# Sixteen transpositions of the identity ahead, later weight loads held until W1 lands, and new filling and draining orders in a two-layer graph attention kernel

**Profile.** The page is one execution under the profiler, slowest core; times in us unless marked ns, Lnnn a source line. Parts: engine busy times, 40 slices in busy tenths (PEclk is TensorE's granted clock), DMA queues, the critical chain, the costliest instruction groups (busy, mean ns, idle before and its releaser), DMA issues.

```text
span 492.0 us, 14995 instructions
## 1 busy us (share of the span) xinstructions
PE 470.5 (96%) x3458; PEld 428.5 (87%) x3458; DVE 433.7 (88%) x1878; ACT 401.6 (82%) x1480; POOL 323.5 (66%) x492
## 2 busy tenths in 40 slices
PE   3899999999999999999999999999999999999984
PEld 3787788999999999999999999999999998989873
DVE  6599888899999999999999999999999999889864
ACT  4477978798888888888888888898888888888841
POOL 4168655677676776677767766767677667576651
PEclk9999999999999999999999999999999999999998
DMA  7111101031101111111011111110111111000003
GB/s 235 55 35 35 34 3 56 6 107 56 53 24 54 54 54 33 54 54 54 23 54 54 54 33 54 54 48 29 54 54 54 33 54 56 25 2 2 24 2 108
DMA packets 29026, 23.77 MB, mean 48 GB/s; under 512 B 1969, under 2 KB 28609, under 8 KB 28994
## 3 DMA queue, kind: packets, MB, share of 16 engines
q1 hardware_dynamic: 27344, 21.44, 14.1%
q10 hardware_dynamic: 1650, 1.97, 1.3%
HBM read 14.56 MB, written 8.39 MB: 47 GB/s over the span
## 4 chain that ended last, share of the span: by engine, by line
PE 87%; issue 4%; POOL 3%; DVE 3%; ACT 2%; DMA 1%; SPq 0%; POOLq 0%; DVEq 0%; ACTq 0%
PE pA L1152 11%; PE pY L1164 6%; PE pX L1123 6%; PE pY L1165 6%; PE pY L1166 6%; PE pX L1125 6%; PE pX L1124 6%; PE pC L1191 6%; PE pA L1145 5%; PE pF L1210 3%; PE pH L1104 3%; PE pF L1212 3%; PE pZ L1134 3%; PE pZ L1137 3%; PE pF L1211 3%
## 5 line engine op out<-in xcount | busy, mean ns | idle before, releaser
L347 POOL TENSOR_TENSOR h_lo<-h,h_hi 128x512 fp32r<-128x512 f32 x64 | 82.6, 1290 | 30.5 <-ACT h_hi L556 30.3
L503 ACT ACTIVATE L<-L,nmax 128x128 f32<-128x128 f32 x256 | 99.1, 392 | 1.7 <-issue 0.7
L363 POOL TENSOR_TENSOR P<-L,rsum 128x512 f32<-128x512 f32 x64 | 66.7, 1043 | 47.7 <-DVE rsum L854 47.7
L1164 PE MATMUL pY<-w_hi,h_hi 128*128 128x258 f32 x256 | 77.1, 301 | 0.5 <-POOL h_lo L347 0.5
L1165 PE MATMUL pY<-w_lo,h_hi 128*128 128x258 f32 x256 | 72.7, 284 | 0.0
L1166 PE MATMUL pY<-w_hi,h_lo 128*128 128x258 f32 x256 | 72.1, 282 | 0.0
L1152 PE MATMUL pA<-PT,xl 128*128 128x128 f32 x512 | 68.1, 277 | 0.3 <-ACT PT L511 0.3
L519 ACT ACTIVATE elu_e<-pA,minus_ones 128x512 f32<-128x512 f32 x64 | 43.9, 686 | 24.1 <-PE pA L1152 23.7
L1152 PEld LDWEIGHTS pA<-PT,xl 128*128 128x128 f32 x512 | 62.4, 192 | 1.1 <-ACT PT L511 0.9
L848 DVE CUSTOM_DVE_ANT_0 L<-pZ,L 128x128 f32<-128x128 f32 x256 | 58.8, 286 | 2.8 <-ACT L L498 1.9
L1123 PE MATMUL pX<-w_hi,hT_hi 128*128 128x512 f32 x128 | 54.7, 428 | 0.0
(11 more groups left out here) (158 smaller groups left out, 1575.1 us busy)
## 6 DMA issues: line engine op xcount, KB each, us to landing
x_all<-in_x SPq DMA_DIRECT2D x32, 256.0 KB, 2.8
out<-x_all SPq DMA_DIRECT2D x32, 256.0 KB, 2.2
adj_all<-in_adj SPq DMA_DIRECT2D x32, 128.0 KB, 2.6
x_all<-in_L_gnn_W ACTq DMA_DIRECT2D x2, 512.0 KB, 5.4
rhs<-lhs SPq DMA_DIRECT2D x64, 6.0 KB
rhs<-lhs SPq DMA_DIRECT2D x64, 1.0 KB
x_all<-in_L_gnn_weights ACTq DMA_DIRECT2D x2, 256.0 KB, 2.8
b_bc<-in_L_gnn_b ACTq DMA_DIRECT2D x1, 256.0 KB, 5.6
```

What stands on the lines that cost most here:

```text
L347: pool.tensor_tensor(h1_lo[p][:, :, :].rearrange("p a b -> p (a b)"), h1[p][:, :], h1_hi[p][:, :, :].rearrange("p a b -> p (a b)").bitcast ...
L363: pool.tensor_tensor(P1[p][:, :, :], L1[p][:, :, :], rsum1[p][:, :].unsqueeze(2).broadcast_to([128, H, 128]), ALU.mult).then_inc(s_P1, 1)
L503: last = act.activation(L1[p][:, h, :], L1[p][:, h, :], ACT.Exp, bias=nmax1[p][:, h:h + 1], scale=-1.0, accum_out=sum1[p][:, h:h + 1])
L1164: pe.matmul(pY[:, 0:C2], h1_hi[p][:, k, :], w2_hi[:, k, :], start=(k == 0), stop=False)
```

**Timings so far.**

- time, median of 3 runs: 493.99 us (493.73 to 495.1)
- time of the profiled execution: 493.72 us
- span of the profiled execution: 492.0 us
- PE busy: 470.5 us, 96%
- PEld busy: 428.5 us, 87%
- DVE busy: 433.7 us, 88%
- ACT busy: 401.6 us, 82%
- POOL busy: 323.5 us, 66%
- PE's share of the chain that ended last: 87%

**Task.**

```python
def gat_layer(x, mask, W, a_src, a_dst, bias, concat):      # H heads of F features
    xl = (x @ W).reshape(B, N, H, F)
    asrc = einsum('bnhf,hf->bnh', xl, a_src); adst = einsum('bnhf,hf->bnh', xl, a_dst)
    e = leaky_relu(asrc[:, :, None, :] + adst[:, None, :, :], 0.2)
    e = where(mask[..., None], e, -1e9)
    attn = softmax(e, axis=1)
    out = einsum('bsdh,bshf->bdhf', attn, xl)
    return (out.reshape(B, N, H * F) if concat else out.mean(axis=2)) + bias

mask = (adj > 0) | eye(N)
h = relu(layernorm(x))
h = elu(gat_layer(h, mask, W1, ..., concat=True))           # 256 -> 4 heads x 128
x = x + gat_layer(h, mask, W2, ..., concat=False)           # 512 -> 256, 1 head
h = relu(layernorm(x))
x = x + h + einsum('bni,doi->bno', h, W3) + take(label_bias, adj, axis=0).sum(axis=2)
```

**Modification.** ScalarE's first group of later loads gets a wait on W1's transfer. TensorE gets 16 transpositions of the identity into a bank that nothing reads from them, before its first stage. The `ramp_up` and `ramp_down` lists of all five engines are written anew; each holds the same stages of the same graphs as before, in another order. The loops' `steps` are unchanged.

```diff
+    WARM_UP = 16
...
             def load_w2(g, p):
                 if not first(g):
                     return
+                act.wait_ge(s_w1dma, 16)
                 act.dma_start(b1_bc[:, :], b1.unsqueeze(0).broadcast_to([128, HF])).then_inc(s_b1dma, 16)
...
             pe.wait_ge(s_ident, 6)
+            for _ in range(WARM_UP):
+                pe.transpose(pF[:, 0:128], ident[:, :], ident[:, :])
...
             pipeline(act,
-                     [(load_w2, 0), (no_edges, 0), (high_w1, 0), (no_edges, 1), (turn_w1, 0), (relu_h, 0),
-                      (high_w2, 0), (no_edges, 2), (load_w3, 0), (no_edges, 3), (score_rows1, 0), (relu_h, 1),
-                      (copy_b1, 0), (no_edges, 4), (turn_w2, 0), (score_rows1, 1), (extra1, 0), (no_edges, 5),
+                     [(high_w1, 0), (turn_w1, 0), (load_w2, 0), (no_edges, 0), (relu_h, 0), (no_edges, 1),
+                      (no_edges, 2), (no_edges, 3), (copy_b1, 0), (score_rows1, 0), (load_w3, 0), (relu_h, 1),
+                      (turn_w2, 0), (extra1, 0), (score_rows1, 1), (no_edges, 4), (high_w2, 0), (relu_h, 2),
...
             pipeline(dve,
-                     [(layer1_consts, 0), (stats1, 0), (stats1, 1), (aggregate1, 1), (turn_att1, 0),
-                      (layer_norm1, 0), (layer2_consts, 0), (low_h, 0), (split_w1_scores, 0), (stats1, 2),
+                     [(layer2_consts, 0), (stats1, 0), (layer1_consts, 0), (turn_att1, 0), (stats1, 1),
+                      (aggregate1, 1), (stats1, 2), (stats1, 3), (layer_norm1, 0), (aggregate1, 3),
+                      (layer_norm1, 1), (split_w1_scores, 0), (low_h, 0), (low_rows1, 0), (zero_counts, 0),
...
             pipeline(pe,
-                     [(turn_att1, 0), (transpose_w1, 0), (transpose_h, 0), (weigh_w1, 0), (score_terms1, 0),
-                      (turn_att2, 0), (transpose_h, 1), (transpose_w2, 0), (score_terms1, 1), (scores1, 0),
+                     [(transpose_w1, 0), (turn_att1, 0), (weigh_w1, 0), (transpose_h, 0), (score_terms1, 0),
+                      (turn_att2, 0), (transpose_h, 1), (transpose_w2, 0), (scores1, 0), (score_terms1, 1),
...
-                      (transpose_P2, 63), (attend2, 63), (convolve, 62), (transpose_h2, 63), (convolve, 63),
-                      (gather_top_label, 63)])
+                      (convolve, 60), (transpose_P2, 63), (attend2, 63), (transpose_h2, 62), (convolve, 61),
+                      (transpose_h2, 63), (convolve, 62), (gather_top_label, 63), (convolve, 63)])
```

More of the change, by code:

```diff
@@ L295, in _ @@
             pipeline(sp,
[L296 to L302, removed]
@@ L303, in _ @@
-                     [(store, 7), (spread_src2, 3), (spread_src1, -1), (load, -6)],
[L304 to L309, removed]
+                     [(load, 0), (load, 2), (load, 4), (load, 6), (spread_src1, 0), (spread_src1, 1),
+                      (spread_src1, 2), (spread_src1, 3), (load, 8), (load, 10), (spread_src1, 4),
+                      (spread_src2, 0), (spread_src2, 1), (load, 12), (spread_src1, 5), (spread_src2, 2),
+                      (spread_src1, 6), (spread_src1, 7), (spread_src2, 3), (spread_src1, 8), (spread_src2, 4),
+                      (load, 14), (spread_src2, 5), (store, 1), (spread_src1, 9), (spread_src2, 6),
+                      (spread_src1, 10), (spread_src2, 7), (store, 3), (spread_src1, 11), (spread_src2, 8),
+                      (load, 16), (spread_src1, 12)],
@@ new lines, in _ @@
+                     [(store, 7), (spread_src2, 3), (spread_src1, -1), (load, -6)],
+                     [(load, 62), (spread_src2, 53), (spread_src1, 57), (spread_src2, 54), (store, 49),
+                      (spread_src1, 58), (spread_src1, 59), (store, 51), (spread_src2, 55), (spread_src1, 60),
+                      (spread_src2, 56), (spread_src2, 57), (store, 53), (spread_src1, 61), (spread_src2, 58),
+                      (spread_src1, 62), (spread_src2, 59), (store, 55), (spread_src1, 63), (spread_src2, 60),
+                      (spread_src2, 61), (spread_src2, 62), (store, 57), (spread_src2, 63), (store, 59),
+                      (store, 61), (store, 63)])
@@ L401, in _ @@
             pipeline(pool,
[L402 to L415, removed]
@@ new lines, in _ @@
+                     [(inverse_std1, 0), (inverse_std1, 2), (low_w1, 0), (mask_off_diagonal, 0),
+                      (mask_off_diagonal, 2), (normalise1, 0), (low_w2, 0), (inverse_std1, 4), (inverse_std1, 6),
+                      (normalise1, 1), (split_h1, 0), (add_bias2, 0), (mask_off_diagonal, 4),
+                      (mask_off_diagonal, 6), (add_bias2, 1), (split_h1, 1), (normalise1, 2), (normalise1, 3),
+                      (normalise2, 0), (split_h1, 2), (normalise2, 1), (add_bias2, 2), (inverse_std2, 0),
+                      (normalise1, 4), (split_h1, 3), (add_bias2, 3), (inverse_std1, 8), (normalise1, 5),
+                      (inverse_std2, 1), (normalise2, 2), (add_bias2, 4), (split_h1, 4), (normalise1, 6),
+                      (mask_off_diagonal, 8), (normalise2, 3), (inverse_std2, 2), (inverse_std1, 10),
+                      (split_h1, 5), (add_bias2, 5), (inverse_std2, 3), (normalise2, 4), (normalise1, 7),
+                      (mask_off_diagonal, 10), (mask_off_diagonal, 12), (split_h1, 6), (inverse_std2, 4),
+                      (normalise2, 5), (inverse_std1, 12), (normalise1, 8), (split_h1, 7), (add_bias2, 6),
+                      (inverse_std2, 5), (normalise2, 6), (normalise1, 9), (split_h1, 8), (inverse_std2, 6),
+                      (normalise2, 7), (normalise1, 10), (split_h1, 9), (add_bias2, 7), (inverse_std1, 14),
+                      (inverse_std2, 7), (normalise1, 11), (add_bias2, 8), (normalise2, 8), (split_h1, 10),
+                      (add_bias2, 9)],
@@ L416, in _ @@
                      [(inverse_std1, -3), (mask_off_diagonal, -2), (add_bias2, 2), (inverse_std2, 4),
                       (normalise1, 0), (normalise2, 3), (split_h1, 1)],
[L418 to L429, removed]
@@ new lines, in _ @@
+                     [(add_bias2, 54), (add_bias2, 55), (normalise1, 56), (normalise2, 53), (inverse_std2, 52),
+                      (mask_off_diagonal, 58), (inverse_std1, 60), (split_h1, 55), (normalise1, 57),
+                      (normalise2, 54), (inverse_std2, 53), (mask_off_diagonal, 60), (split_h1, 56),
+                      (add_bias2, 56), (add_bias2, 57), (normalise1, 58), (inverse_std2, 54), (split_h1, 57),
+                      (normalise2, 55), (normalise1, 59), (inverse_std1, 62), (split_h1, 58), (inverse_std2, 55),
+                      (normalise2, 56), (normalise2, 57), (add_bias2, 58), (normalise1, 60), (split_h1, 59),
+                      (mask_off_diagonal, 62), (inverse_std2, 56), (normalise1, 61), (normalise2, 58),
+                      (inverse_std2, 57), (split_h1, 60), (add_bias2, 59), (normalise1, 62), (add_bias2, 60),
+                      (split_h1, 61), (normalise2, 59), (inverse_std2, 58), (normalise1, 63), (normalise2, 60),
+                      (inverse_std2, 59), (split_h1, 62), (add_bias2, 61), (add_bias2, 62), (normalise2, 61),
+                      (split_h1, 63), (inverse_std2, 60), (add_bias2, 63), (inverse_std2, 61), (normalise2, 62),
+                      (normalise2, 63), (inverse_std2, 62), (inverse_std2, 63)])
@@ new lines, in _ @@
+                     [(exp1, 55), (relu_h, 57), (extra1, 56), (exp2, 52), (elu_exp, 54), (score_rows2, 53),
+                      (score_rows1, 57), (exp1, 56), (high_h1, 54), (copy_PT1, 55), (no_edges, 60), (relu_h2, 51),
+                      (copy_PT2, 52), (extra2, 53), (features2, 53), (elu_exp, 55), (extra1, 57), (exp2, 53),
+                      (high_h1, 55), (score_rows2, 54), (relu_h, 58), (copy_PT2, 53), (copy_PT1, 56), (exp1, 57),
+                      (score_rows1, 58), (extra2, 54), (features2, 54), (relu_h2, 52), (elu_exp, 56), (exp2, 54),
+                      (no_edges, 61), (relu_h, 59), (extra1, 58), (score_rows1, 59), (copy_PT2, 54), (high_h1, 56),
+                      (relu_h2, 53), (copy_PT1, 57), (features2, 55), (exp1, 58), (extra1, 59), (score_rows2, 55),
+                      (relu_h, 60), (elu_exp, 57), (exp1, 59), (high_h1, 57), (extra2, 55), (score_rows1, 60),
+                      (copy_PT1, 58), (exp2, 55), (features2, 56), (score_rows2, 56), (elu_exp, 58), (relu_h2, 54),
+                      (copy_PT2, 55), (no_edges, 62), (high_h1, 58), (extra2, 56), (relu_h, 61), (copy_PT1, 59),
+                      (features2, 57), (score_rows2, 57), (exp2, 56), (score_rows1, 61), (extra1, 60),
+                      (elu_exp, 59), (extra2, 57), (relu_h2, 55), (copy_PT2, 56), (exp2, 57), (exp1, 60),
+                      (copy_PT2, 57), (features2, 58), (high_h1, 59), (relu_h, 62), (extra1, 61),
+                      (score_rows2, 58), (no_edges, 63), (copy_PT1, 60), (score_rows1, 62), (exp1, 61),
+                      (extra2, 58), (elu_exp, 60), (exp2, 58), (score_rows2, 59), (relu_h2, 56), (extra1, 62),
```

(100 more changed lines are left out.)

236 lines of the change are left out of this document (61 added, 175 removed).

**Predicted.** The prediction took TensorE as the limit in most of the span, at half pace in the opening. From 494.0 us it took 4.5 for the opening and 0.7 for the drain, giving 488.8 us, range 485.5 to 492.5.

**Outcome.** Run time stayed within half a per cent, up by 0.40%.

The changed kernel is slightly slower: 495.33 us, median of 12 runs (492.96 to 497.01), against 493.11 us, median of 12 runs of the kernel before. The ratio is 1.0040, with a 95% interval of 1.0026 to 1.0055. The forecast of 488.8 us (485.5 to 492.5) missed, on the wrong side. The profiled execution of the changed kernel took 495.38 us with a span of 493.7 us; its busy times are 477.6 us for PE (7.1 more than before) and 428.9 us for DVE (4.8 less).

The account below looks back on a forecast made before the run.

Parts of the forecast that it names:

- Real work starts about 2 us sooner: Opening: identity transpositions end near 5.5 us, W1 lands near 5.3 us and its transpositions come first, about 2 us earlier.
- The pace doubles by then: Opening: sixteen identity transpositions from near 2.05 us, lasting 3.4 us, might have doubled TensorE's pace when real work starts.
- the 14 us of half-pace work: TensorE's opening from 7.5 to 21.5 us, about 12 us of it busy, was to shrink by up to 6 us.
- the first graphs come up to 8 us ahead: End of the opening: earlier start and doubled pace together would put the first graphs up to 8 us ahead.
- the sum: Whole kernel: 494.0 us, less 4.5 for the opening and 0.7 for the draining order, gives 488.8 us.
- counter-case: Opening: pace not held, W2 late, more TensorE holes beside full VectorE; 2 us gained are lost, 495.5 us; slower 0.06.
- VectorE takes part of the gain: VectorE, busy 9.37 and 9.46 of 10 us from 30 to 50, must do its preparation in a shorter opening.
- the 4.5 us that the prediction let through to the end: Of the up to 8 us gained in the opening, 4.5 us was to reach the kernel's end.
- The loop is the same: Loop between opening and drain: no change claimed.
- The new draining order gives 0.7 us: End of the kernel: last product starts at 487.81 us after a serial chain; the new order was credited with 0.7 us.

**Why the prediction was wrong.**

**The main cause.** The changed kernel is 2.2 us slower (495.33 against 493.11 us) because the new orders put 512 KB of W3 and 384 KB of graphs 6 and 7 in front of the 6 KB of score rows that TensorE needs for its first score product. The product that needs the rows started 5.0 us after their issue, and all four engines all but stood still for 2.4 us of that. It began at 18.43 us, against 18.37 us before, so a head start of 2 us was gone; and with that gap TensorE stayed at the half level of its clock until 31.2 us, where the kernel before reached the full one at about 21.5 us. With both transfers moved behind the rows, and nothing else, the changed kernel took 489.5 us, 5.8 us less and 3.7 us under the kernel before. With W3 alone moved it took 489.9 us, with graphs 6 and 7 alone 488.6 us. That the half pace lasted as long as to 31.2 us may also lie in what came next, eight matmuls of two columns on W2: they started at 22.6 us at half pace and took 3.4 us. Before the change, and in each run that moved a transfer or filled the gaps, the pace was up again before them, they took about 1.85 us, and the pace held. Their share was not tried by itself.

**Real work starts about 2 us sooner: right, and lost again by the first score product.** W1's transpositions started at 5.65 us against 7.72 us before, straight behind the 16 transpositions of the identity, which took 3.7 us. W1 landed by 5.62 us, when the load that waits for it was issued, against 5.87 us before: 0.25 us earlier, where the prediction had it near 5.3 us. The larger part of the head start comes from the order, in which W1's transpositions no longer stand behind the wait of 7.5 us for the attention rows.

**The pace doubles by then, the 14 us of half-pace work shrinks by up to 6 us, and the first graphs come up to 8 us ahead: this is the step that failed.** The pace did double early, at 7.3 us: W1's transpositions took 0.21 us a step up to 7.20 us, and the eight matmuls of two columns that came next (16 records in the trace) took 1.95 us, where they took 3.57 us in the changed kernel without the 16 transpositions. But that was TensorE's next work, with short waits for VectorE around it, and the pace fell again at 10.7 us. From 7.3 to 10.7 us no wait was longer than 0.4 us and PE was busy for 2.75 us in all. "If the pace has doubled by then" was taken as if it would also stay so. The half pace grew to the 20.5 us from 10.7 to 31.2 us instead of shrinking. The first second-layer projection came at 38.5 us against 34.2 us: 4.3 us late, not 8 us ahead. With 49 more transpositions in the gaps, and the 2.4 us wait still in place, the pace was at half for 3.4 us only after its first rise, that projection came at 34.7 us, and the kernel took 491.3 us by the median (489.3 to 495.8). So an estimate from the medians gives the half pace about 4 of the 5.8 us and the wait the rest; how the two divide is not settled closer than that, since the ratio with the gaps filled has an interval of 0.9909 to 1.0012 against the kernel before. The 16 transpositions by themselves are not harmful: added alone to the kernel before they brought 0.8 us (492.4 us, ratio 0.9974 to 0.9995), and the changed kernel without them took 496.1 us, with the rise that stays again at 31.2 us. What they are worth once the rows come first was not tried.

**What the sum left out.** It had no term for the row transfer, without giving a reason. The diff moves the load of graphs 6 and 7 ahead of the first spreading of rows, and W3's load behind ScalarE's copy of the same rows, so that W3 is issued at 12.6 us and not at 10.2 us, just ahead of the rows at 13.4 us. The first product with them then waits 2.4 us, where it did not wait before the change. The prediction's counter-case named unheld pace, late W2 and more holes, and put them at 495.5 us. That this is close to the measured 495.3 us is in part luck: the lack of a held pace was right, but the loss of the 2 us that it names would give only the 494.0 us it started from, and it had W2 as the late transfer, where TensorE's work on W2 ran without a wait at 13.7 us. It also had 6 chances in 100.

**VectorE takes part of the gain: not what happened in the changed kernel.** VectorE was busy 8.68 of the 10 us from 30 to 40, less than the 9.37 before: it waited 1.4 us for ScalarE (L487) up to 30.9 us, where no wait of that stretch was longer than 0.2 us before. Where the gain did arrive, VectorE was as full as was said (4.84, 4.87 and 4.87 of 5 us in the stretches from 20 to 35 us with both transfers moved), and TensorE fell to 4.00 of 5 us busy from 30 to 35 us. There the first second-layer projection was 3.0 us ahead of the kernel before, the transposition of graph 10's first-layer attention weights 4.6 us ahead, and the time 3.7 us shorter (489.5 us). So the 4.5 us that the prediction let through to the end is near what the new filling order can bring, once the rows come first.

**The loop is the same: right. The new draining order gives 0.7 us: not shown.** From the transposition of graph 10's first-layer attention weights to the end of the span it is 395.0 us in the changed kernel and 395.3 us before, 0.3 us less. But the five other kernels with the new drain have 395.3 to 395.9 us, and the kernel before with only the transpositions added, which has the old drain, 395.7 us. A gain of 0.7 us would not be told from this spread, and on the mean there is none (395.5 us with either drain).

**The wait that the diff adds** was not tried by itself. In the new order ScalarE's later loads stand behind its first copy of W1, which waits for the same transfer, so the order already holds them: they were issued from 7.57 us on, 1.9 us after ScalarE began its copy of W1 at 5.63 us.

The point of the first rise varied from run to run. With the same 16 transpositions from near 2.07 us on, the matmuls got short (a transposition of 0.42 us became one of 0.32 us or less) at 7.3, 7.1, 6.2, 5.3, 5.2 and 5.1 us in six profiled executions, a spread of 2.2 us. Whether the spread of the changed kernel's times, 4.05 us (492.96 to 497.01), comes from this is not shown.

W3 is on ScalarE's queue and the rows are on SyncE's. With W3 alone moved behind the rows, the time from their issue to their product still fell, from 5.0 to 3.1 us. How the two queues share the transfer engines is not shown by any of the runs.

**What to carry to other kernels.**

In these runs a raised clock was worth only what the work behind it held (raised at 7.3 us, it fell at 10.7 us): before adding work to raise it, read the next 20 us of TensorE's order for waits and for matmuls of few columns, and expect little of the early rise if there are some (here it brought 0.8 us by itself). When orders are rewritten, look for the smallest transfer that something waits for, and for the bulk loads of *every* queue that are issued in the microsecond or two ahead of it (here 5.0 us from issue to product with two such loads ahead, 3.1 and 3.6 us with one, 2.35 us with none); a load that nothing needs for 10 us belongs behind it. A short stall in an opening can cost more than its length: here a wait of 2.4 us, and the half pace that went with it, cost 5.8 us.

**What the runs showed of the hardware that was not expected.**

- The clock fell without a long wait of TensorE. In the changed kernel the full level was granted from 7.3 us (the transposition at 7.20 us took 0.32 us, those ahead of it 0.42 us) to 10.7 us; PE was busy for 2.75 us of that, 1.95 us with two-column matmuls, and its longest wait was 0.4 us. Which of the two made it fall was not tried apart. With seven transpositions between those matmuls and more in the waits behind them, PE was busy for 9.37 of the 9.40 us from 7.2 to 16.6 us, and the full level held from 5.3 us (where a transposition went from 0.42 us to 0.27 us) to 18.9 us, the end of the 2.4 us wait for the rows.
- After a fall, 12.8 us in which PE was busy for 12.77 us (18.4 to 31.2 us) passed at half level before the full level came back; 3.4 us of them were eight two-column matmuls (L1091, 16 records). With both bulk transfers moved behind the rows, the full level was back at 17.4 us, 2 us after the score product started at 15.4 us; with graphs 6 and 7 alone moved it was back at 15.4 us, 0.8 us ahead of that product.
- In these profiles the granted clock reads 1.00 in the opening also where the pace was half: before the change a 512-column matmul took 0.43 us a step at 20.2 us and 0.23 us at 28.6 us, both in stretches marked 1.00, and without the 16 transpositions W2's took 0.21 us a step at 15 to 17 us in stretches marked 1.00. The step of a known matmul was the better witness there.
- The steps of the last product show the same at the other end: the changed kernel's last seven matmuls ran at half pace, 0.21 us a step and at a granted clock of 0.50, after TensorE had been waiting in the drain (it was busy for 5.50 of the 8.57 us from 480.0 to 488.57 us, its longest wait 1.2 us). The chain of waits, end of the changed kernel (start us, us, what): a step of graph 62's product is 0.12 us, one of graph 63's 0.21 us. Before the change that product began at 487.81 us with steps of 0.12 us; here it begins 0.8 us later.

```profile
487.62 0.12 PE pF L1217
...
488.58 0.55 PE pF L1216
...
489.77 0.21 PE pF L1217
```
